# The last stage of a one-layer audio tower: expert rows loaded at once, their addition split over two engines, one store per group

**Profiler page.** The page is one execution under the profiler, slowest core; times in us unless marked ns, Lnnn a source line. Parts: engine busy times, 40 slices in busy tenths (PEclk is TensorE's granted clock), DMA queues, the critical chain, the costliest instruction groups (busy, mean ns, idle before and its releaser), DMA issues.

```text
span 1425.1 us, 22831 instructions
## 1 busy us (share of the span) xinstructions
PE 1215.9 (85%) x7296; PEld 953.1 (67%) x7297; DVE 736.0 (52%) x1782; ACT 449.4 (32%) x947; POOL 443.8 (31%) x428
## 2 busy tenths in 40 slices
PE   0587899989989998999899989989996889999940
PEld 0365777767776777777677767776775767777730
DVE  2343654465346445643653474447345356666647
ACT  0142332333232223323322323233222234444432
POOL 0052150324124231503150324224140733333333
PEclk9798899999998998999899989998997899999975
DMA  5300000100010000000000100000011313333336
GB/s 133 125 2 9 21 31 1 36 8 30 0 43 0 30 19 24 20 10 29 15 30 0 42 1 30 15 0 0 30 59 75 138 56 107 108 110 109 117 135 234
DMA packets 38427, 70.60 MB, mean 50 GB/s; under 512 B 5757, under 2 KB 28160, under 8 KB 36480
## 3 DMA queue, kind: packets, MB, share of 16 engines
q1 hardware_dynamic: 27552, 48.68, 10.8%
q0 software_dynamic: 6672, 17.45, 3.3%
q10 hardware_dynamic: 4176, 4.13, 0.9%
HBM read 43.81 MB, written 27.48 MB: 50 GB/s over the span
## 4 chain that ended last, share of the span: by engine, by line
PE 73%; DVE 10%; ACT 7%; issue 5%; DMA 2%; POOL 1%; SPq 1%; DVEq 0%; ACTq 0%; POOLq 0%
PE ps L713 20%; PE ps L799 8%; PE ps L877 6%; PE ps L868 4%; PE ps L1038 4%; PE ps L816 4%; PE ps L830 4%; PE ps L870 4%; PE ps L869 4%; PE ps L719 3%; PE ps L792 2%; DMA x_in<-in_x 2%; PE ps L1017 2%; PE ps L1015 2%; PE ps L1016 2%
## 5 line engine op out<-in xcount | busy, mean ns | idle before, releaser
L419 POOL TENSOR_TENSOR kM<-kT,colv 128x1024 f32<-128x1024 f32 x64 | 121.7, 1913 | 164.5 <-DVE kT L1154 75.0
L400 POOL TENSOR_TENSOR vare<-mv,epsv 128x4 f32<-128x4 f32 x24 | 4.8, 200 | 474.6 <-DVE mv L1114 474.6
L1133 DVE TENSOR_REDUCE mx<-ps 128x16 f32<-128x1024 f32 x64 | 78.3, 1224 | 114.5 <-PE ps L799 114.5
L1163 DVE SCALAR_TENSOR_TENSOR gate<-gate,ps 128x512 f32<-128x512 f32 x64 | 44.0, 688 | 177.5 <-ACT gate L572 177.5
L533 ACT ACTIVATE pT<-ps 128x512 f32<-128x512 f32 x128 | 76.5, 597 | 187.4 <-PE ps L816 187.4
L713 PE MATMUL ps<-nT,attnw 128*128 128x512 f32 x256 | 119.7, 618 | 8.4 <-ACT nT L538 8.4
L877 PE MATMUL ps<-w,xT 128*128 128x256 f32 x512 | 124.0, 385 | 0.4 <-DVE xT L1167 0.4
L799 PE MATMUL ps<-kM,qE 128*128 128x256 f32 x512 | 123.8, 385 | 0.5 <-POOL kM L419 0.5
L526 ACT ACTIVATE probs<-scores 128x1024 f32<-128x1024 f32 x64 | 67.7, 1057 | 144.9 <-DVE scores L1135 144.9
L868 PE MATMUL ps<-hdT,w 128*128 128x512 f32 x256 | 109.2, 427 | 4.2 <-DVE xT L1167 2.8
L816 PE MATMUL ps<-ident,probs 128*128 128x128 f32 x512 | 80.9, 281 | 33.8 <-ACT probs L526 13.4
(11 more groups left out here) (162 smaller groups left out, 2373.7 us busy)
## 6 DMA issues: line engine op xcount, KB each, us to landing
m<-sent SPq DMA_DIRECT2D x72, 130.0 KB, 2.1
zg<-back SPq DMA_DIRECT2D x8, 1024.0 KB, 6.5
x_in<-in_x SPq DMA_DIRECT2D x16, 496.0 KB
wu_whole<-in_ew SPq DMA_DIRECT2D x1, 4096.0 KB, 13.6
my<-y_mid SPq DMA_DIRECT2D x32, 128.0 KB, 2.4
out<-my ACTq DMA_DIRECT2D x16, 252.0 KB
y_mid<-y SPq DMA_DIRECT2D x7, 512.0 KB, 3.0
attnw<-in_attn_w SPq DMA_DIRECT2D x1, 2048.0 KB, 12.9
```

The lines of the kernel that those rows point to most:

```text
L419: pool.tensor_tensor(kM[:, j % 2, :, :, :, :].rearrange("p c s r k -> p (c s) r k"), src, own, ALU.mult)\
L1133: link("ab"[a], g, dve.tensor_reduce(mx[:, j % 2, :], both.rearrange("p s (r k) -> p (s r) k", k=SLOT), AX, ALU.max))
```

**Starting point.**

- time, median of 3 runs: 1426.96 us (1426.59 to 1430.27)
- span of the profiled execution: 1425.1 us
- busy share of the span: TensorE 85%, VectorE 52%, ScalarE 32%, Pool 31%
- first load of the last stage issued: 1375.38 us
- first join starts: 1380.31 us
- last addition to `my` ends: 1419.58 us

**Computes.**

```python
def rmsnorm(x, w):
    v = jnp.mean(jnp.square(x), axis=-1, keepdims=True)
    return x * jax.lax.rsqrt(v + EPS) * w
...
    sel = jnp.take_along_axis(eo, topi[:, :, None], axis=1)
    moe_out = jnp.sum(topw[:, :, None] * sel, axis=1).reshape(b, s, d)
    return rmsnorm(moe_out, moe_norm_w)
...
    h = h + _L0_ffn_ref(_layernorm(h, axis=-1), ...)    # dense_out + sparse_out
```

**Modification.** The buffer `pairs_in` holds the row pairs of all 8 groups, on memory that the expert weights used before; all 8 loads are issued in a row. Of a group's four columns of slots VectorE adds two and Pool the other two (`join_late`); ScalarE waits for both. VectorE joins group g + 1 before it finishes group g, and Pool joins its half of g + 1 before it takes the power of g. SyncE stores each group with one transfer of 128 partitions, padding slots included, which the host cuts off. The loops are written out.

```diff
         wu_whole = beneath("wu_whole", [P, E, C, 2 * D])
+        pairs_in = beneath("pairs_in", [P, G, T, 2, D])
         wu_low = s2("wu_low", [P, E, C, 2 * D], F32R)
...
-        zg = s2("zg", [P, 2, T, 2, D])
...
-        s_got = [sem(f"s_got{i}") for i in range(2)]
+        s_got = [sem(f"s_got{i}") for i in range(G)]
...
             pairs = back.rearrange("(g p x) i -> g p (x i)", p=P, x=2 * T)
 
-            def load_pairs(g, r):
-                sp.dma_start(zg[:, r, :, :, :].rearrange("p j k i -> p (j k i)"), pairs[g]).then_inc(s_got[r], 16)
-
             for s in s_back:
                 sp.wait_ge(s, NT // 4 * 16)
-            for r in range(2):
-                load_pairs(r, r)
-            with sp.Fori(0, G // 2 - 1) as i:
-                for r in range(2):
-                    sp.wait_ge(s_moe, 2 * i + r + 1)
-                    load_pairs(2 * i + r + 2, r)
-            sp.wait_ge(s_out, G * 32)
+            for g in range(G):
+                sp.dma_start(pairs_in[:, g, :, :, :].rearrange("p j k i -> p (j k i)"), pairs[g]).then_inc(s_got[g], 16)
+            for g in range(G):
+                sp.wait_ge(s_my, g + 1)
+                sp.dma_start(out[g].rearrange("j p i -> p j i"), my[:, g * T:(g + 1) * T, :]).then_inc(s_out, 16)
+            sp.wait_ge(s_out, G * 16)
...
-            def moe_power(g, r):
+            def join_late(g):
+
+                pool.wait_ge(s_got[g], 16)
+                if g >= 2:
+                    pool.wait_ge(s_mt, g - 1)
+                pool.tensor_tensor(moe[:, g % 2, T // 2:T, :], pairs_in[:, g, T // 2:T, 0, :], pairs_in[:, g, T // 2:T, 1, :],
+                                   ALU.add).then_inc(s_moe_late, 1)
+
+            join_late(0)
+            for g in range(G):
+                r = g % 2
+                if g + 1 < G:
+                    join_late(g + 1)
                 pool.wait_ge(s_mss, g * T + T)
                 pool.tensor_tensor(mms[:, r, :], mss[:, r, :], epsv[:], ALU.add).then_inc(s_mms, 1)
                 pool.wait_ge(s_mms, g + 1)
                 pool.tensor_tensor(mrms[:, r, :], mms[:, r, :], nhalf[:], ALU.pow).then_inc(s_mrms, 1)
-
-            with pool.Fori(0, G // 2) as i:
-                for r in range(2):
-                    moe_power(2 * i + r, r)
...
-            def mean_squares(g, r, first):
+            for g in range(G):
                 act.wait_ge(s_moe, g + 1)
-                if not first:
+                act.wait_ge(s_moe_late, g + 1)
+                if g >= 2:
                     act.wait_ge(s_mrms, g - 1)
                 for j in range(T):
-                    act.activation(mjunk[:, r, j, :], moe[:, r, j, :], ACT.Square, scale=D ** -0.5,
-                                   accum_out=mss[:, r, j:j + 1]).then_inc(s_mss, 1)
-
-            def store(g):
-                for s in range(2):
-                    rows = slice(SLOT * s, SLOT * s + TOK)
-                    act.wait_ge(s_my, g + 1)
-                    act.dma_start(out[g, :, s].rearrange("j t i -> t j i"), my[rows, bass.ds(g * T, T), :]).then_inc(s_out, 16)
-
-            for r in range(2):
-                mean_squares(r, r, True)
-            with act.Fori(0, G // 2 - 1) as i:
-                for r in range(2):
-                    mean_squares(2 * i + r + 2, r, False)
-                    store(2 * i + r)
-            for r in range(2):
-                store(G - 2 + r)
+                    act.activation(mjunk[:, g % 2, j, :], moe[:, g % 2, j, :], ACT.Square, scale=D ** -0.5,
+                                   accum_out=mss[:, g % 2, j:j + 1]).then_inc(s_mss, 1)
...
             dve.wait_ge(s_yin, G * T * 16)
 
-            def join(g, r, first):
-
-                dve.wait_ge(s_got[r], half_of(g, r) * 16 + 16)
-                if not first:
-                    dve.wait_ge(s_my, g - 1)
-                dve.tensor_tensor(moe[:, r, :, :], zg[:, r, :, 0, :], zg[:, r, :, 1, :], ALU.add).then_inc(s_moe, 1)
-
-            def finish(g, r):
-
+            def join(g):
+
+                dve.wait_ge(s_got[g], 16)
+                dve.tensor_tensor(moe[:, g % 2, 0:T // 2, :], pairs_in[:, g, 0:T // 2, 0, :], pairs_in[:, g, 0:T // 2, 1, :],
+                                  ALU.add).then_inc(s_moe, 1)
+
+            join(0)
+            for g in range(G):
+                r = g % 2
+                if g + 1 < G:
+                    join(g + 1)
                 dve.wait_ge(s_mrms, g + 1)
                 for j in range(T):
                     ins = dve.scalar_tensor_tensor(out=moe2[:, r, j, :], in0=moe[:, r, j, :], scalar=mrms[:, r, j:j + 1],
                                                    in1=rowv[:, W_MOE, :], op0=ALU.mult, op1=ALU.mult)
                 ins.then_inc(s_mt, 1)
                 dve.wait_ge(s_mt, g + 1)
-                to = my[:, bass.ds(g * T, T), :]
+                to = my[:, g * T:(g + 1) * T, :]
                 dve.tensor_tensor(to, to, moe2[:, r, :, :], ALU.add).then_inc(s_my, 1)
-
-            for r in range(2):
-                join(r, r, True)
-            with dve.Fori(0, G // 2 - 1) as i:
-                for r in range(2):
-                    finish(2 * i + r, r)
-                    join(2 * i + r + 2, r, False)
-            for r in range(2):
-                finish(G - 2 + r, r)
...
-    out = nc.dram_tensor("out", (G, T, 2, TOK, D), F32, kind="ExternalOutput").ap()
+    out = nc.dram_tensor("out", (G, T, P, D), F32, kind="ExternalOutput").ap()
...
-    return r.results[0]["out"].reshape(B, TOK, D)
+    return r.results[0]["out"].reshape(B, SLOT, D)[:, :TOK]
```

More of the change, by code:

```diff
@@ L197, in program @@
                  "ylast order_t tiles zero padded wu wd split high low yin "
-                 "m_ps mT mT_low mup_ps mgate mu mhid mhT_ps mhT mdown meta parts portion target z zfence moe "
+                 "m_ps mT mT_low mup_ps mgate mu mhid mhT_ps mhT mdown meta parts portion target z zfence moe moe_late "
                  "mss mms mrms mt my out").split()
@@ L206, in program @@
          s_order_t, s_tiles, s_zero, s_padded, s_wu, s_wd, s_split, s_high, s_low, s_yin, s_m_ps, s_mT, s_mT_low, s_mup_ps,
-         s_mgate, s_mu, s_mhid, s_mhT_ps, s_mhT, s_mdown, s_meta, s_parts, s_portion, s_target, s_z, s_zfence, s_moe, s_mss, s_mms,
+         s_mgate, s_mu, s_mhid, s_mhT_ps, s_mhT, s_mdown, s_meta, s_parts, s_portion, s_target, s_z, s_zfence, s_moe, s_moe_late, s_mss, s_mms,
          s_mrms, s_mt, s_my, s_out) = (sems[name] for name in names)
```

**After the run.** About level: a run takes 0.29% more time than it did.

The kernel after takes 1433.24 us (median of 20 runs, 1430.67 to 1436.69); the kernel before, run beside it, 1428.30 us (20 runs). The ratio is 1.0029, with a 95% interval of 1.0018 to 1.0040: about 4.1 us more. That is also the distance of the two means (1433.45 against 1429.38 us); the medians lie 4.9 us apart. The times of the kernel before spread from 1426.53 to 1434.33.

The account below looks back on a forecast made before the run. The prediction took VectorE to pace the last stage, 50 us from the first load; six longer steps (+5.5), the first group (+0.8) and the store (-2.2) gave about +4 us: 1431 us, range 1422 to 1437.

Parts of the forecast that it names:

- A step of 5.7 us: Last stage, from one scaling's end to the next: VectorE and Pool halves take turns, about 5.7 us instead of 4.79.
- The terms of the step: Last stage: Pool's half 0.96, addition to `my` 1.23, VectorE's half 0.6, power 1.0 to 1.1, scaling 1.67, handovers 0.2 to 0.3 us.
- 0.8 us more at the first group: Start of the last stage: the first group's two halves don't overlap, which adds about 0.8 us.
- 2.2 us back from the store of 128 partitions: End of the span: from last addition to end some 3.3 us instead of 5.5, saving 2.2 us.
- Nothing from loading everything at once: Last stage's loads: they wait for joins, not the reverse, so issuing all at once saves nothing by itself.
- The other side: Last stage: Pool and VectorE overlap after all, step 4.4 us, time about 1422 us; chance for faster 0.13.
- The sum: Whole change: six longer steps +5.5, first group +0.8, store -2.2, about +4 us, at the edge of slower.

**Why the prediction was right.**

The change made the kernel slower by 0.29% (interval 0.18% to 0.40%), 4.1 us, where about 4 us was forecast, with nearly the same chance for no difference (0.44) and for slower (0.43). The main cause is the split of the addition: Pool's half was put into the ring that paces the last stage (VectorE scales a group, Pool joins its half of a later one, Pool takes the power, VectorE scales the next), and in that ring Pool and VectorE take turns. With all else kept and only the split undone, the kernel took 1425.61 us, 0.9976 of the time of the kernel before, and its last stage was 8.5 us shorter than the change's (45.7 against 54.2 us).

Point by point:

- *A step of 5.7 us from one group's scaling to the next, in place of 4.79, because the engines take turns.* Measured 5.79. The mechanism is shown twice over. With VectorE's additions reading one operand from PSUM (whatever stood there, so that the sums are not the reference's), Pool's half fell from 2.23 to 1.27 us and the step to 4.4. With both halves done two groups ahead, out of the ring, the turns stayed and the six steps fell from 34.7 to 25.1 us in all (4.45 us for a middle one). Either brings the stage to the length that it has with the split undone (45.59 and 45.55 against 45.72 us, where the change has 54.18); the loss needs both the turns and the place.
- *The terms of the step.* Forecast: the addition to `my` 1.23, Pool's half 0.96, VectorE's half 0.6, the power 1.0 to 1.1, the scaling 1.67, handovers 0.2 to 0.3. In the trace one step is cut at each end of a turn: 1.22, then 1.12 until Pool's half ends, 0.56 until VectorE's does, 1.02, 1.67, and handovers of 0.20, together 5.79. Only Pool's half was too small: it was taken as half of a Pool multiplication of 1024 elements, and undisturbed it takes 1.25 to 1.27 us, of which 1.12 come behind VectorE's addition.
- *0.8 us more at the first group, because its halves don't overlap.* Measured 0.72, from the first load to the end of the first scaling (12.10 against 11.38). The reason given covers most of it: the first join ends 0.49 us later after the first load (6.65 against 6.16). Then Pool's half of the second group, held to 1.77 us by VectorE's, stands ahead of the addition of epsilon, which begins only at 1385.69 although the squares end at 1385.18.
- *2.2 us back from the store of 128 partitions.* Measured 2.27: the end of the span follows the last addition by 3.25 us instead of 5.52. The number of transfers and the engine that issues them changed along with the partitions, and no run separates these.
- *Nothing from loading everything at once.* No VectorE or Pool instruction after the first two groups waits for a load, before or after. No run put the old loads back alone.
- *The other side: if the engines overlapped, a step of 4.4 us and about 1422 us.* That was the right price for a condition that didn't hold: once it was made to hold, with the PSUM operands, the step was 4.43 us on average and the ratio 0.9964, which is 1421.8 us for a kernel that took 1426.96 before.

The sum, +5.5 +0.8 -2.2, met +6.00 +0.72 -2.27 in the trace, which is 4.46 us of the stage with 0.01 for the rest. One gain went unseen: the written-out loops. With the split undone the step was 4.47 us rather than 4.79, so the six steps gave about 1.9 us that no term of the sum had; the closer sequence of VectorE's instructions, below, is the likely source. In the changed kernel VectorE waits for Pool in every step, and most of this gain does not show. So against the same kernel without the split, the split costs 8.5 us of the stage, and not the 6.3 us (5.5 + 0.8) that the sum puts on it against the kernel before.

The Trainium skill has the rule for the turns (SBUF — State Buffer, section "Who interferes with whom"): a VectorE instruction with two SBUF inputs contends with a GpSimd instruction that reads SBUF, and the one that comes second blocks until the first is done. The traces agree: VectorE's half of 0.69 us took 1.76 when Pool had started 0.04 us earlier, and 0.69 when its second operand was in PSUM. The page on Pool (the Trainium skill, GPSIMD Engine Reference, section "Elementwise — side-by-side cycle accounting") gives 4497 ns for an addition of 2048 elements; a quarter of it is an estimate of 1.12 us, nearer to the measured 1.27 than the 0.96 that was used.

**What to carry to other kernels.**

Before an elementwise operation is split between VectorE and Pool, look in the trace for small Pool instructions that end just after a VectorE instruction does: if they do, as here, add the two halves up instead of taking the longer one. Then see what stands behind the helper's half in its own queue: work for a later group, placed ahead of the step that everyone waits for, is paid for in every round, and more buffers can move it out (here two more of `moe`). That alone need not make a split pay: here it only brought the stage back to its length without the split (45.55 against 45.72 us). A store's shape is worth what the end of the trace shows after the last computation, and can be counted on separately.

**What was not expected of the hardware.**

VectorE's scaling, with two tensors and a scalar per partition in SBUF, also gives way to Pool's addition: 2.67 us for four instructions that take 1.67 alone, one Pool half longer by 1.0 us. Before the change it looked immune, since the only Pool work beside it was on four elements a partition.

VectorE's instructions inside a hardware loop that address `my` by a register follow later than the same ones written out. The timeline of the kernel before has both, inside the loop and behind it:

```profile
1394.67 1.67 DVE L1480 SCALAR_TENSOR_TENSOR moe<-moe,mrms,rowv 128x256 f32<-128x256 f32 x4 [0.90 <-POOL mrms L512]
...
1396.50 1.23 DVE L1485 TENSOR_TENSOR my<-my,moe 128x1024 f32 x1 [0.15 <-DVE moe L1480]
1397.83 1.22 DVE L1474 TENSOR_TENSOR moe<-zg 128x1024 f32<-128x1024 f32 x1
1398.97 1.66 DVE L1480 SCALAR_TENSOR_TENSOR moe<-moe,mrms,rowv 128x256 f32<-128x256 f32 x4
...
1413.82 1.67 DVE L1480 SCALAR_TENSOR_TENSOR moe<-moe,mrms,rowv 128x256 f32<-128x256 f32 x4 [0.90 <-POOL mrms L512]
...
1415.52 1.22 DVE L1485 TENSOR_TENSOR my<-my,moe 128x1024 f32<-128x1024 f32 x1
```

Inside, the addition to `my` starts 0.16 us after the scaling ends and the join 0.10 us after that addition; behind the loop the addition starts 0.03 us after the scaling. With the split undone and the loops written out, the addition follows by 0.03 us and the join by none. That is 0.3 us for a step; whether the loop or the register address costs it was not separated. In the same loop the scaling at 1398.97, whose tiles have fixed addresses, starts before the join (1397.83 + 1.22) has ended, so the loop does not put a gap ahead of every instruction.

The two stores of 63 partitions per group were slow for their size. In the answer on DMA for the kernel before, in 40 slices from 1372 us to the end, the engines' busy tenths and the rate stay low at the end; from 1410 us on almost only stores run:

```profile
DMA  0006999489993098889958988995566655455550
GB/s 0 0 0 123 376 444 432 204 191 444 407 413 130 0 167 265 296 245 383 376 249 248 432 346 249 353 411 221 202 216 217 214 177 184 133 128 197 147 182 30
```

There they move 128 to 217 GB/s, until the last slice, with the engines 4 to 6 tenths busy, where loads of 128 partitions reach 444. In the kernel after, the stores of 128 partitions reach 394 GB/s, with the engines 9 tenths busy (from 1415 us to the end):

```profile
DMA  9200000000006999000000000009995000899700
GB/s 384 75 0 0 0 0 0 0 0 0 0 0 226 394 381 345 3 0 0 0 0 0 0 0 0 0 3 363 381 384 197 0 0 0 288 384 391 265 0 0
```

The Trainium skill has a rule that would explain this (DMA: Bandwidth & Descriptors, section "Why a DMA increments its semaphore by 16 and not by 1"): a transfer uses the largest number of engines up to 16 that divides its slowest dimension on both sides. For 63 that would be 9 of 16, or 0.56. The best rates of the two traces, 217 and 394 GB/s, stand at 0.55, which agrees; the busy share is at most a little above it (61% from 1411 to 1412 us). No run counted the engines.
